# A shifted copy of GpSimd's near operand, attention weights stored by halves, and the running maximum shifted through memory

## The diff under test

Three things change, and no place in the tables that order the engines' work does. First, a new tile `dshift` holds a copy of `dsub`, two elements further along; a transfer fills it once per batch, and GpSimd reads it in place of `dsub` for the chunks with v = 0 and g > 0 (7 of 32). Second, `ev` keeps one buffer for each half of the lags instead of two for whole rows, each half is written to memory by a transfer of its own as soon as it is evicted, and the eviction of a block waits for the write of the block just before it rather than the one before that. Third, the maximum is shifted by writing `gmax` to a memory buffer with two transfers and reading it back with one, whose addresses make the shift, instead of by 16 transfers from tile to tile.

```diff
+    ROW = 8 + T + 16
+    shift_buf = nc.dram_tensor("shift_buf", (P * ROW,), F32)
...
-        ev = sb("ev", [P, 2, H, LAGS])
+        ev = sb("ev", [P, 2, H, LAGS // 2])
...
+        dshift = sb("dshift", [P, 2 + 2 * T])
...
                 sp.wait_ge(gmax_ready, v["batch"])
                 for f in range(2):
-                    for l in range(8):
-                        r = slice(64 * f + 8 * l, 64 * f + 8 * l + 8)
-                        sp.dma_start(t1[r, :], gmax[r, 8 - l:8 - l + T]).then_inc(shifted, 16)
+                    dst = bass.AP(shift_buf, f * (64 * ROW - 8), [[ROW, 64], [1, 8 + T]])
+                    sp.dma_start(dst, gmax[64 * f:64 * f + 64, 0:8 + T]).then_inc(gmax_out, 16)
+                sp.wait_ge(gmax_out, 32 * v["batch"])
+                src = bass.AP(shift_buf, 8, [[8 * ROW - 1, 16], [ROW, 8], [1, T]])
+                sp.dma_start(t1[:, :], src).then_inc(shifted, 16)
...
-                sp.wait_ge(w_free[BANK[f"ev{tt}b"]], v["evicted"][tt])
-                dst = bass.AP(scratch, (LAGS + P * tt) * ZROW, [[ZROW, P], [ZH, H], [1, LAGS]])
-                sp.dma_start(dst, ev[:, tt % 2, :, :]).then_inc(z_written[tt], 16)
+                for part in range(2):
+                    sp.wait_ge(w_free[BANK[f"ev{tt}{'ab'[part]}"]], v["evicted"][tt][part])
+                    dst = bass.AP(scratch, (LAGS + P * tt) * ZROW + 32 * part, [[ZROW, P], [ZH, H], [1, LAGS // 2]])
+                    sp.dma_start(dst, ev[:, part, :, :]).then_inc(z_written[tt][part], 16)
...
                 for tt in range(max(0, (k - 1) // 2), k // 2 + 1):
-                    sp.wait_ge(z_written[tt], v["stored"])
+                    for part in range(2):
+                        sp.wait_ge(z_written[tt][part], v["stored"])
...
                 if nxt:
                     sp.wait_ge(proj_ready, v["made"])
                     sp.dma_start(xTp[:, :], x_cols(next_cols)).then_inc(xp_in, 16)
+                if exists(it, 0):
+                    sp.wait_ge(dsub_ready, 2 * (it + 1))
+                    if it > 0:
+                        sp.wait_ge(zp_ready, NCH * it - 3)
+                    sp.dma_start(dshift[:, 2:2 + 2 * T], dsub[par][:, :, :].rearrange("p f t -> p (f t)")).then_inc(dshift_in, 16)
...
-                    now = dsub[par][:, :, :].unsqueeze(1).to_broadcast([P, n, 2, T])
+                    if v == 0 and g > 0:
+                        pool.wait_ge(dshift_in, 16 * (it + 1))
+                        near = dshift[:, 2:2 + 2 * T].rearrange("p (f t) -> p f t", f=2)
+                    else:
+                        near = dsub[par][:, :, :]
+                    now = near.unsqueeze(1).to_broadcast([P, n, 2, T])
...
-                    wait(dve, z_written[(tt - 2) % TT], 16 * (b + 1 if tt >= 2 else b))
+                    wait(dve, z_written[(tt - 1) % TT][part], 16 * (b + 1 if tt >= 1 else b))
                     src = W[BANK[name]][:, :].rearrange("p (g h u) -> p g h u", g=4, u=8)
-                    dst = ev[:, tt % 2, :, 32 * part:32 * part + 32].rearrange("p h (g u) -> p g h u", g=4)
+                    dst = ev[:, part, :, :].rearrange("p h (g u) -> p g h u", g=4)
                     dve.tensor_copy(dst, src).then_inc(w_free[BANK[name]], 1)
```

More of the change, by code:

```diff
@@ L240, in block_kernel @@
         shifted = sem("shifted")
-        z_written = [sem(f"z_written{i}") for i in range(TT)]
+        gmax_out = sem("gmax_out")
+        dshift_in = sem("dshift_in")
+        z_written = [[sem(f"z_written{i}{p}") for p in "ab"] for i in range(TT)]
         band_in = [sem(f"band_in{i}") for i in range(2)]
@@ L394, in body @@
                     v["max_transposed"] = (bank_use(b, "maxT", COUNTED_BY_BLOCKS) + 1)
-                    v["evicted"] = [(bank_use(b, f"ev{t}b") + 1) for t in range(TT)]
+                    v["evicted"] = [[bank_use(b, f"ev{t}{p}") + 1 for p in "ab"] for t in range(TT)]
                     v["block"] = [(NB * b + k - 1) for k in range(NB)]
@@ L611, in group_max @@
                         return
-                    wait(dve, shifted, 256 * b)
+                    wait(dve, shifted, 16 * b)
                     dve.tensor_tensor(gmax[:, 8 + t0:8 + T], lv[:, g, 0:T - t0], PD[:, t0:], ALU.max).then_inc(run_max, 1)
@@ L945, in max_transposed @@
                 def max_transposed(b):
-                    pe.wait_ge(shifted, 256 * (b + 1))
+                    pe.wait_ge(shifted, 16 * (b + 1))
                     w = free(b, "maxT")
```

## The program it belongs to

```python
disp = (x @ W_disp) per head (16 heads, 16 wide);  val = (x @ W_val) per head (8 wide)
strain[t, lag] = disp[t - 63 + lag] - disp[t]                   # 64 lags
bond   = gelu(strain @ W_strain + rel_emb @ W_pos) @ W_bond
damage = sigmoid(gelu(strain @ W_dmg + b_dmg) @ W_dmg_out + b_dmg_out)
weights = softmax(where(causal, bond - 10 * damage, -inf), lags)
x = layernorm(x + (sum over lags of weights * val window) @ W_cproj)
h = silu(x @ w1.T * s1) * (x @ w2.T * s2)
h = gelu(h @ h1.T * sh1);  h = gelu(h @ h2.T * sh2)
x = layernorm(x + h @ w3.T * s3)
```

## The kernel as it stood

| | before |
|---|---|
| time, median of 3 runs (lowest, highest) | 2242.41 us (2240.7, 2245.2) |
| the profiled execution: its own time, and its span | 2242.23 us, 2240.5 us |
| TensorE matmul, busy | 2062.7 us (92%) |
| VectorE, busy | 1789.4 us (80%) |
| ScalarE, busy | 2044.8 us (91%) |
| GpSimd, busy | 2039.3 us (91%) |
| GpSimd differences, near operand first (v = 0, 1, 2): count, mean | 384, 3987 ns |
| GpSimd differences, near operand second (v = 3): count, mean | 128, 3820 ns |
| weight write `band_scratch<-ev`: count, size, issue to landing | 64, 512 KB, 4.0 us |
| band read `band<-band_scratch`: count, size, issue to landing | 128, 512 KB, 5.8 us |
| shift of the maximum `xTv<-gmax`: count, size | 256, 16 KB |

### Profiler output for the unedited kernel

How to read it: one execution, slowest core, us unless ns; L and a number is a source line. 1 busy time by engine, 2 the same in 40 slices (tenths; PEclk the granted TensorE clock), 3 DMA queues, 4 the chain that set the end, 5 groups by cost and what they waited for, 6 DMA issues and landing times.

```text
span 2240.5 us, 47125 instructions
## 1 busy us (share of the span) xinstructions
PE 2062.7 (92%) x20438; PEld 854.9 (38%) x20438; DVE 1789.4 (80%) x2285; ACT 2044.8 (91%) x1492; POOL 2039.3 (91%) x600
## 2 busy tenths in 40 slices
PE   5767769999999999999999999999999999999887
PEld 1113324343434434343433434344343434344453
DVE  6777788888988888888878888888888889887421
ACT  5999999999999999999999999999999999999211
POOL 7999999999999999999999999999999999999000
PEclk8888989999999999999999999999999999999999
DMA  4001415141240515132141513214051513214240
GB/s 170 1 6 28 91 25 109 25 101 33 56 79 16 108 25 105 35 80 49 34 91 25 105 34 82 49 40 87 20 114 25 104 29 70 60 25 100 56 87 10
DMA packets 426190, 133.66 MB, mean 60 GB/s; under 512 B 400000, under 2 KB 417536, under 8 KB 425472
## 3 DMA queue, kind: packets, MB, share of 16 engines
q1 hardware_dynamic: 425984, 130.65, 27.3%
HBM read 83.96 MB, written 42.47 MB: 56 GB/s over the span
## 4 chain that ended last, share of the span: by engine, by line
PE 38%; POOL 26%; ACT 23%; DVE 5%; DMA 3%; issue 3%; SPq 1%; POOLq 0%; DVEq 0%
POOL zp L487 25%; PE W L1036 12%; ACT zp L787 9%; ACT zv L787 9%; PE LD L933 8%; PE LB L933 7%; PE W L1023 3%; DMA band<-band_scratch 3%; PE W L1000 3%; DVE zv L567 2%; ACT th L792 1%; DVE ev L637 1%; PE PD L890 1%; ACT logit L802 1%; PE W L976 1%
## 5 line engine op out<-in xcount | busy, mean ns | idle before, releaser
L487 POOL TENSOR_TENSOR zp<-dsub,pair 128x2048 f32<-128x2048 f32 (+1 forms) x384 | 1518.8, 3987 | 29.7 <-PE LD L933 17.8
L567 DVE SCALAR_TENSOR_TENSOR zv<-pair,relR,PA 128x992 f32<-128x992 f32 (+7 forms) x1008 | 1176.1, 1213 | 12.1 <-PE LB L933 10.6
L787 ACT ACTIVATE zp<-zp 128x1856 f32<-128x1856 f32 (+8 forms) x512 | 922.2, 1801 | 18.3 <-POOL zp L487 17.4
L787 ACT ACTIVATE zv<-zv 128x1856 f32<-128x1856 f32 (+8 forms) x512 | 921.3, 1800 | 0.7 <-DVE zv L567 0.6
L933 PE MATMUL LD<-zp,ctr 128*32 128x496 f32 (+7 forms) x4032 | 532.7, 591 | 84.8 <-ACT th L792 45.6
L933 PE MATMUL LB<-zv,ctr 128*32 128x496 f32 (+7 forms) x4032 | 529.7, 588 | 16.1 <-ACT zv L787 12.6
L487 POOL TENSOR_TENSOR zp<-pair,dsub 128x2048 f32<-128x2048 f32 x128 | 489.0, 3820 | 2.2 <-PE LD L933 2.2
L933 PEld LDWEIGHTS LD<-zp,ctr 128*32 128x32 f32 x4032 | 106.4, 111 | 372.2 <-issue 166.3
L1036 PE MATMUL W<-hid,h2t 128*128 128x512 f32 x512 | 246.6, 613 | 0.7 <-ACT hid L826 0.7
L1036 PE MATMUL W<-hid,h1t 128*128 128x512 f32 x512 | 243.1, 610 | 1.2 <-ACT hid L826 0.7
L933 PEld LDWEIGHTS LB<-zv,ctr 128*32 128x32 f32 x4032 | 110.1, 111 | 268.4 <-issue 159.9
(11 more groups left out here) (114 smaller groups left out, 1722.5 us busy)
## 6 DMA issues: line engine op xcount, KB each, us to landing
band<-band_scratch SPq DMA_DIRECT2D x128, 512.0 KB, 5.8
band_scratch<-ev SPq DMA_DIRECT2D x64, 512.0 KB, 4.0
band_scratch<-logit SPq DMA_DIRECT2D x4, 1152.0 KB, 13.6
xTp<-in_xT SPq DMA_DIRECT2D x16, 256.0 KB, 4.6
xTv<-gmax SPq DMA_DIRECT2D x256, 16.0 KB
xTv<-in_xT SPq DMA_DIRECT2D x16, 256.0 KB, 2.7
rows<-in_x SPq DMA_DIRECT2D x16, 256.0 KB, 6.0
out<-rows SPq DMA_DIRECT2D x16, 256.0 KB, 2.3
```

The costliest lines, as they stand in the source:

```text
L487: pool.tensor_tensor(o, first_in, second_in, ALU.subtract).then_inc(zp_ready, 1)
L567: ins = dve.scalar_tensor_tensor(out=z[:, i, :, 0:w], in0=pair_at(par, BOND, lag, [[T, 2], [1, w]]), scalar=relR[:, 63 - lag:64 - lag], in ...
L787: act.activation(z, z, ACT.Gelu, bias=0.0, scale=sign).then_inc(g_ready, 1)
```

## On the chip

About level: a run takes 0.21% less time than it did.

The change made the kernel faster by 4.5 us: 2238.03 us (median of 10 runs, 2235.98 to 2239.93) against 2242.52 us of the kernel before in the same session, a ratio of 0.9979 with a 95% interval of 0.9969 to 0.9988. The profiled execution of the kernel after took 2239.93 us, with a span of 2238.2 us. 2227 us had been predicted.

A forecast was written before the change was run, and what follows sets the result against it. GpSimd was taken as the one full engine early, with GpSimd, ScalarE and TensorE all nearly full in the steady stretch. Terms 11 + 5 + 4 - 5 = 15 us less, 2242 to 2227 us, between 2210 and 2250.

The forecast's parts named there:

- GpSimd is the one full engine: Early stretch, before the MLP has joined: GpSimd is busy 125.36 us against 121.67 for ScalarE.
- The speed of the copied reads: GpSimd's slow v = 0 subtractions fall from 4.66 to 3.83 us: 0.83 us for 7 chunks, 5.8 us a batch.
- The first batches: The first two batches give nearly all of GpSimd's saving, about 11 us.
- The other batches: After the first two, ScalarE has 0.86 us in 128 to give: 12 us at most over 14 batches, 5 counted.
- The halved writes: Last batch: each halved weight write has as many packets as a whole one, giving back about 5 us.
- the way to a slower kernel: Single buffers make evictions wait, stalling VectorE then TensorE about 3 us a batch, 45 in all, near 2265; slower: chance 0.21.
- The shift of the maximum: Last batch: three issues and one more round trip replace sixteen issues lasting 10.67 us, saving some 4 us.

## Looking back

### Why the prediction had the direction and not the size

The prediction was 15 us less, 2227 us: 16 from the copy (11 in the first two batches, 5 in the others), 4 from the maximum's shift, less 5 given back by the halved writes in the last batch. Measured were 4.5 us less, 2238.03 against 2242.52 us. The direction was right, and so was what the prediction expected of the copied reads and, in the main, of the last batch. Two steps failed. The first two batches were to give 11 us, since GpSimd is the one full engine there: they gave 7.0, and 4.6 were left at the start of the fifth batch. And the halved writes were put at nothing outside the last batch: they cost some 8.7 us in all, 5.3 of them in the last batch. By the medians of whole kernels the copy is worth some 11 us, the halved writes cost 8.7 and the shift saves 2.5, each uncertain by 2 to 3 us; 11 + 2.5 - 8.7 is 4.8.

The main cause of the small outcome: in a steady batch GpSimd was one of three engines at their limit, and relieving it alone left the other two there. It was relieved of 82 us (busy 2039.3 to 1956.9 us), 56 us of it in eleven steady batches, and these took 1414.0 us after and 1412.8 before. TensorE and ScalarE fill such a batch together: ScalarE is busy for 127.2 of 128.5 us, and TensorE for 125.7, which with its waits for ScalarE (1.7 us once a batch, behind the exponential) comes near to the whole. With 3.5 us a batch of Gelu left out of the kernel after, the first four steady batches (from the fifth of the sixteen on) took 128.17 us each instead of 128.61; with 2.9 us of matmuls left out, 128.16; with both, 126.70. Over eleven batches the same kernels took 128.22, 128.62 and 128.04 us against 128.55: some later batches were long for a reason that is open, so that this rests on the first four. With the same two things left out of the kernel before, those four took 128.13 us, 128.12 without; the two of them at full clock took 127.91 and 127.71 us, with GpSimd busy for 127.07 in each: there it was the third engine at the limit. So the copy's saving is real, and most of it has no taker as long as the other two stay as they are.

- The speed of the copied reads. The prediction took it that an operand shifted by two elements brings the slow chunks from 4.66 to 3.83 us. Right: 3.82 us. But 4.66 us was the longest of the slow chunks; GpSimd was relieved of 82 us in 16 batches, 5.2 us a batch instead of the 5.8 counted.
- The first batches. The prediction counted 11 us from two batches, nearly all of GpSimd's saving. The first gave 5.1 us (119.4 us from chunk to chunk instead of 124.6), the second 1.9, and the third took 2.5 more than before; by the fifth the kernel was 4.6 us ahead. The step that failed is "GpSimd is the one full engine" there: it was full, but in the second batch ScalarE, at 121.2 us of work, was only 3.5 us behind it. The trace before had the sign: ScalarE waited for GpSimd 12.4 us in the first batch and 2.5 us in the second, so that a faster GpSimd had little to give in the second (after the change these waits were 7.4 and 0.4 us, and ScalarE waited 4.1 us for TensorE in the second). In the third GpSimd also waited 2.5 us for the copy, whose transfer stands behind other transfers in SyncE's queue; but that is not shown to be why the third was longer, since it took 131.1 and 130.8 us too in the kernels with the memory shift alone and the split writes alone, which have no copy.
- The other batches. The prediction gave them 5 us of the 12 that ScalarE had idle. With the copy as the only difference (the kernel after against the same without the copy) eleven batches were 3.1 us shorter, and their median went from 128.59 to 128.30 us: near the forecast, and near the 2 us by which single profiles differ. The reason was off: the idle time of ScalarE was put down as room that GpSimd could give; its releaser in the waits was TensorE, 14.3 us of it, and GpSimd was not listed.
- The halved writes. The prediction charged 5 us, in the last batch, and named the single buffer only as the way to a slower kernel, at 45 us. In the last batch it was right: from the first transposition of the weights to the next product with `wval` (the projection of the values) it took 30.78 us with the memory shift alone and 36.04 with the halved writes added, 5.3 more; 3.8 of these come with the split alone. But the whole kernel paid 8.7 us (with the memory shift alone it took 2240.21 us, with halved writes added 2248.32), so some 3 us stand outside the last batch, where the prediction had put nothing. In the profiles the median of the eleven steady batches went from 128.14 to 128.59 us, and to 128.41 with the split alone: a few tenths of a microsecond a batch, far from the 3 us a batch that the prediction had named as the way to a slower kernel. About half of the 8.7 us is the number of packets: splitting the writes of the kernel before with its buffers kept cost 4 us (2245.78 us). The rest is put down to the single buffer by subtraction. It is seen in the last batch, where TensorE waits 6.08 us for an eviction that waits for the write before it, where 0.88 us had been; but the next wait, for the band, is shorter, and 1.5 us remain.
- The shift of the maximum. The prediction counted 4 us in the last batch. There it saved 6.1 us: TensorE no longer waits 3.27 us for the shifted maximum, and no longer runs the next 6 us at a granted clock of 0.50. The whole kernel with this part alone gained only 2.5 us (0.9981 to 0.9998 of before); where the other 3.6 us went is open.

On the packets, the Trainium skill ("DMA: Bandwidth & Descriptors", section "Why small descriptors are slow (HBM only)") says that each packet has a fixed overhead beside its bytes: 3 cycles, with 8 for the data of 256 bytes. By that a pair of 128-byte packets takes 14 cycles for 11, an estimate of 27% more from that page. The trace agrees in kind and shows more: as an estimate, if each packet takes the queue's mean of 23 ns (27.3% of 16 engines over 2240.5 us, by 425984 packets), the whole weight writes took about 3010 us of engine time, and the split ones some 1350 us more, 45%.

Not settled: the profiled executions of the kernel after and of the one without the copy are 5.3 us apart (2239.93 and 2245.26 us), the medians 10.3, so that half of the copy's 11 us is seen in the medians and not located in a trace. The profiled execution of the first was the slowest of its ten, that of the second the fastest of its ten.

### What to carry to other kernels

An engine that is 99% busy is not yet the one that others wait for: before counting its saving, look in the waits, stretch by stretch, for who waits for it. In the second batch ScalarE waited 2.5 us for GpSimd, and 1.9 us of some 5 were gained; in the steady batches no such wait was listed, and the saving turned into GpSimd's own idle time. Where three engines stand within some 1% of each other, as here, relieving one gave next to nothing until the others were relieved too, and the cost of making room for the change (here smaller buffers and twice the packets) took most of it. Half a transfer with packets half as long took nearly as long as the whole one had, so count what a split costs in every batch and not only where nothing hides it.

### What the runs showed of the hardware

- GpSimd's subtraction of 128x2048 float32 took 4.57 to 4.66 us for v = 0, where it stands alone in the timeline, and 3.82 us with the near operand of the same values two elements further along, in all 112 cases (3807 to 3851 ns). The Trainium skill ("GPSIMD Engine Reference", section 3.1, "Elementwise — side-by-side cycle accounting") gives 4497 ns for an addition of this size and no dependence on where the operands stand; here the measurement decides, and its two values lie on both sides of that figure.
- Half a write of 256 KB landed in 3.9 us and the whole one of 512 KB, with as many packets, in 4.0 us (medians).
- In the last batch of the kernel before TensorE waited 3.27 us for the shifted maximum, and its granted clock was 0.50 (1.2 GHz) for the 6.35 us that followed; the same four matmuls took 3.62 us there, and 1.88 us at 1.00 in the kernel after, where it did not wait.
- With matmuls and Gelu left out of the kernel before, TensorE's granted clock was 0.99 over eleven steady batches, where it had been 1.00. In the kernel after with both left out, a batch at full clock had TensorE busy for 123.21 us, and one at a granted 0.99 for 124.80.
